# A state-space tower kernel: the batch loop rolled up, and half of an input load moved ahead in its queue

### What is the reference?

```python
proj = hidden_states @ W_in.T                      # hidden_states: layer norm of h
u, gate = jnp.split(proj, 2, axis=-1)              # 2048 channels each
u = silu(depthwise_conv(u, conv_w) + conv_b)       # 4 taps
dt, Bm, Cm = jnp.split(u @ Wx.T, [R, R + N], axis=-1)   # R = 64, N = 16
dt, Bm, Cm = rmsnorm(dt), rmsnorm(Bm), rmsnorm(Cm)
delta = softplus(dt @ Wdt.T + dt_bias)

def step(state, xs):
    d_t, B_t, C_t, u_t = xs
    state = exp(d_t[..., None] * A) * state + (d_t * u_t)[..., None] * B_t[:, None, :]
    return state, einsum('bdn,bn->bd', state, C_t)

y = (scan(step) + u * D_param) * silu(gate)
return y @ W_out.T
```

### What was edited?

The first six of the eight passes over the sequences become one hardware loop on every engine, with the sequence number in a register; the last two stay written out, as their flags differ. The Python conditions on b become constants for the loop. On SyncE the issue of the second half of the next xln moves: it stood in the last step of pair 6, behind that step's wait for the scanned output, its small loads (ssm_par, ssm_wdt, ssm_u) and the store of y; it now stands ahead of the step, right behind the issue of the first half. Its wait for the gate projection (g_mm) is the same.

```diff
@@ schedule (all compute engines)
                 step(1, pair + 1, lead(pair + 1, ahead_last), b, nxt=ahead, close=True, wo_k=split_wo(1, PAIRS - 1))
 
-            for b in range(BATCH):
-                sequence(b, b < BATCH - 1, b < BATCH - 2)
+            with eng.Fori(0, BATCH - 2) as b:
+                sequence(b, True, True)
+            sequence(BATCH - 2, True, False)
+            sequence(BATCH - 1, False, False)
 
@@ SyncE, step
             def step(s, ps, pi, next_w, next_small, x_b=None):
                 scanned(s, ps, next_small)
-                if x_b is not None:
-
-                    next_xln(x_b, 1)
                 if pi is not None:
                     projected(s, pi)
                     if x_b is not None:
@@ SyncE, sequence
                 step(0, pair, more, 0 if ahead_last else None, DT - 2)
                 if ahead_last:
                     next_xln(b + 2, 0)
+                    next_xln(b + 2, 1)
                 step(1, pair, more, 1 if ahead_last else None, DT - 1, b + 2 if ahead_last else None)
                 pair += 1
                 more = pair + LEAD if ahead_last else None
@@
-            for b in range(BATCH):
-                sequence(b, b < BATCH - 1, b < BATCH - 2)
+            with sp.Fori(0, BATCH - 2) as b:
+                sequence(b, True, True)
+            sequence(BATCH - 2, True, False)
+            sequence(BATCH - 1, False, False)
             for s in range(2):
                 sp.wait_ge(u_st[s], 16 * (PAIRS * BATCH + 1))
                 sp.wait_ge(y_st[s], 16 * (PAIRS * BATCH + 1))
```

### What does the profiler show before the change?

The page is one execution under the profiler, slowest core; times in us unless marked ns, Lnnn a source line. Parts: engine busy times, 40 slices in busy tenths (PEclk is TensorE's granted clock), DMA queues, the critical chain, the costliest instruction groups (busy, mean ns, idle before and its releaser), DMA issues. The chain is left out here.

```text
span 5045.5 us, 70953 instructions
## 1 busy us (share of the span) xinstructions
PE 4588.9 (91%) x22884; PEld 3571.0 (71%) x22884; DVE 4025.2 (80%) x3208; ACT 2670.2 (53%) x4795; POOL 3209.3 (64%) x1452
## 2 busy tenths in 40 slices
PE   8798999999999999999999999985555999998999
PEld 4476777777777677777777777764444888887998
DVE  7643999999999999999999999999996333334554
ACT  1243776777677677767777767775554111111111
POOL 1002998999899899999989989999995000000000
PEclk9998999999999999999999999996677999998999
DMA  8997344543633633553363363332113545552221
GB/s 290 348 334 287 140 140 159 195 140 140 217 137 140 238 121 136 179 197 132 136 232 140 140 214 140 140 110 92 33 31 89 159 141 141 150 150 89 83 79 71
DMA packets 387237, 785.58 MB, mean 156 GB/s; under 512 B 57649, under 2 KB 207953, under 8 KB 347634
## 3 DMA queue, kind: packets, MB, share of 16 engines
q1 hardware_dynamic: 377906, 750.60, 43.0%
q0 software_dynamic: 4608, 16.78, 1.2%
q10 hardware_dynamic: 4608, 16.78, 0.8%
HBM read 564.36 MB, written 219.69 MB: 155 GB/s over the span
## 5 line engine op out<-in xcount | busy, mean ns | idle before, releaser
L697 POOL TENSOR_TENSOR ssm_db<-ssm_du,ssm_b_all 128x1024 f32<-128x1024 f32 x1024 | 2408.5, 2385 | 52.0 <-POOL ssm_du L711 19.3
L1103 DVE TENSOR_TENSOR_SCAN ssm_da<-ssm_da,ssm_db 128x1024 f32<-128x1024 f32 x768 | 1753.4, 2283 | 46.2 <-ACT ssm_da L910 32.4
L753 PE MATMUL ssm_p_in<-early 128*128 128x512 f32 x5712 | 1447.9, 406 | 49.0 <-DMA early<-xln_scratch 27.1
L910 ACT ACTIVATE ssm_da<-ssm_delta,ssm_par 128x511 f32<-128x511 f32 x2048 | 1328.1, 680 | 0.0
L753 PEld LDWEIGHTS ssm_p_in<-early 128*128 128x128 f32 x5712 | 1066.5, 190 | 323.6 <-issue 76.9
L772 PE MATMUL ssm_p_y<-ssm_ident,ssm_h 128*128 128x128 f32 x8192 | 1098.0, 287 | 202.3 <-POOL ssm_h L704 176.4
L772 PEld LDWEIGHTS ssm_p_y<-ssm_ident,ssm_h 128*128 128x128 f32 x8192 | 991.7, 149 | 370.3 <-POOL ssm_h L704 232.4
L1113 DVE TENSOR_TENSOR ssm_h<-ssm_da,ssm_c_all 128x1024 f32<-128x1024 f32 x768 | 940.4, 1225 | 61.5 <-PE ssm_p_y L772 36.0
L704 POOL TENSOR_TENSOR ssm_h<-ssm_h,ssm_c_all 128x1024 f32<-128x1024 f32 x256 | 605.6, 2366 | 177.0 <-DVE ssm_h L1103 177.0
L1103 DVE TENSOR_TENSOR_SCAN ssm_h<-ssm_da,ssm_db 128x1024 f32<-128x1024 f32 x256 | 583.2, 2278 | 2.4 <-ACT ssm_da L910 2.4
L908 ACT COPY ssm_da<-ssm_reset 128x2 f32<-128x2 f32 x1024 | 168.0, 164 | 656.2 <-DVE ssm_h L1113 509.9
(11 more groups left out here) (140 smaller groups left out, 3739.0 us busy)
## 6 DMA issues: line engine op xcount, KB each, us to landing
early<-w_scratch SPq DMA_DIRECT2D x112, 2048.0 KB, 8.1
xln_scratch<-emb_xhl SPq DMA_DIRECT2D x32, 1024.0 KB, 4.9
early<-xln_scratch SPq DMA_DIRECT2D x64, 512.0 KB, 6.9
w_scratch<-early SPq DMA_DIRECT2D x16, 2048.0 KB
u_scratch<-ssm_u_new SPq DMA_DIRECT2D x128, 256.0 KB, 3.3
g_scratch<-ssm_g_new SPq DMA_DIRECT2D x128, 256.0 KB, 3.6
ssm_u<-u_scratch SPq DMA_DIRECT2D x128, 256.0 KB, 3.0
ssm_b_all<-bc_scratch SPq DMA_DIRECT2D x64, 512.0 KB, 8.0
```

The lines of the kernel that those rows point to most:

```text
L697: pool.tensor_tensor(db[:, j % DR], du[:, s:s + 1, :].to_broadcast([P, G, L]), b_all[:, G * j:G * j + G, :], ALU.mult).then_inc(db_ok, 1)
L753: mm = pe.matmul(bank[:].rearrange("p (t n) -> p t n", t=TT), w[:, s, a, at:at + P], xln[:, :, c, k, :], start=(k == 0 and n_ == 0), stop= ...
L910: a = nc.scalar.activation(da[:, j % 2, n_, 1:L], delta[:, s, 1:L], ACT.Exp, scale=par[:, s, G * j + n_:G * j + n_ + 1])
L1103: dve.tensor_tensor_scan(at.rearrange("p n l -> p (n l)"), da[:, j % 2].rearrange("p n l -> p (n l)"), db[:, j % DR].rearrange("p n l -> p ...
```

### How long did it take before?

| quantity | value |
|---|---|
| median of 3 runs | 5047.32 us |
| profiled execution: its time, its span | 5047.32 us, 5045.5 us |
| granted TensorE clock, mean | 0.956 |
| busy: PE, DVE, POOL, ACT | 91%, 80%, 64%, 53% of the span |
| busy in 2500 to 3020 us: PE, DVE, POOL, ACT | 494.70, 506.78, 483.67, 368.06 us of 520 |
| DVE scan L1103 waiting for ACT L910, 700 to 3400 us | 32.4 us, 12 times, longest 6.9 |
| PE L753 waiting for the xln load, 700 to 3400 us | 15.1 us, 6 times, longest 4.2 |
| PE L797 waiting for the load of ssm_par, 700 to 3400 us | 13.8 us, 6 times, longest 3.5 |
| queues q8 and q14, kind instruction | 59 packets, 0.97 MB; 56 packets, 0.46 MB |

### What was predicted before the run?

The prediction took VectorE's scans and products to bound the state-space stage, with spare time at the batch boundaries. It summed 5047 + 15 (moved load) + 5 (outer loop) = 5067 us, range 5044 to 5092.

### What happened to the run time?

Change in run time: +0.69%.

The changed kernel took 5081.59 us (median of 4 runs, 5077.85 to 5086.36) against 5046.85 us before on the same chip: slower by 0.69% (ratio 1.0069, 95% interval 1.0052 to 1.0088), or 34.7 us. The forecast was 5067 us.

What follows compares the result with a forecast made beforehand.

Steps and rivals of the forecast that it cites:

- the moved load: At six batch boundaries: ssm_par queued behind 4 MB delays the dt product and VectorE's scan, 2.5 us each, +15 us.
- the outer loop: Register work added to waits plus five far jumps back, estimated at 1 us a jump, +5 us.
- the far jump back of the outer loop: Five jumps back between passes over the sequences, estimated at 1 us each since the inner loop shows none on VectorE.
- the register work: Register work that the outer loop adds to waits; no size of its own, within the +5 us for the loop.
- The mechanism: At batch boundaries: ssm_par, behind xln's second half, lands with it, so the dt product starts 4.8 us late.
- the boundary used for the sum: Batch boundary where the gate's last matmuls end at 2956.8 us and VectorE's scan, 4.3 us idle, starts at 2981.3.
- the 2.9 us forecast for this boundary: Scan's delay at that boundary: dt product 4.8 us late, less the 1.9 us xln wait saved.
- the average wait of 2.5 us: TensorE's wait for xln's second half at a batch boundary, 2.5 us on average, which the moved load takes away.
- 5034: Strongest other way: ssm_par lands in about 2 us, xln wait goes (15 us), loop free, about 5034 us; faster 0.13.

Runs made afterwards that it cites:

- run 72: Not a follow-up run: in "over the whole run 72 instead of 59", 72 counts q8 packets of the changed kernel (5081.59 us), 59 those of the kernel before.

### Why was the prediction right in direction and wrong in its terms?

The prediction said slower, 5067 us within 5044 to 5092; the kernel took 5081.59 us. It put 15 us on the moved load and 5 us on the outer loop. Measured apart, the moved load cost nothing (ratio 0.9988) and the loop cost 0.52%, some 26 us. That the total lay in the range is in part luck: the term that was to bring three quarters of the loss brought none, and the small one was five times too small.

**Main cause: the far jump back of the outer loop (forecast 1 us each).** At each of the five jumps TensorE stands still for 5.3 us (26.7 us in all, and the trace shows nothing that it waits for), and VectorE, which bounds the stage, ends up 4.7, 4.8, 2.2, 4.4 and 7.0 us later. With the loop alone, the load in its old place, the kernel took 5075.12 us, 0.52% over before. With the outer loop on TensorE alone it took 5065.32 us, 0.37% over, and VectorE's shift across the jumps was nearly the whole loop's (21.6 us; 20.3 us with every engine looped, 23.1 us in the change). With two sequences in the loop's body, so two jumps instead of five, TensorE had two such stalls and the kernel took 5060.87 us. The prediction took the jump's price from the inner loop, which shows none on VectorE; that is the step that failed, as the inner loop is short.

The stall is followed by slow work. Behind each jump the granted TensorE clock stood at 1.2 GHz for 6.8 us, and the 24 xln matmuls took 7.9 to 8.3 us instead of 6.05 us at the first such place of the kernel before. So TensorE loses some 2 us more at each jump than it stands still. Which share of VectorE's shift this makes wasn't measured apart.

That the stall is a fetch of code is supported, not shown. From 560 to 800 us, deep in the inner loop, a single packet came on the queue that brings TensorE's code; in the 6 us around the first outer jump a packet came on that queue too, two more in the next 12 us, and over the whole run 72 instead of 59. The outer body is the code of six steps (two of them in the inner loop, four written out), the inner body that of two. The Trainium skill, "Advanced Engine Details and Errata", section "ISA Cache", gives just two lines of 16 KB to the fetched code (32 KB, on TensorE 128 KB). For TensorE the fetched packets agree with that line, 16,384 bytes each; those of q14 are 8,192 bytes. The same page, section "Control Flow Timing", has 51 to 108 ns for a branch. By that, an estimate for five jumps is half a microsecond; the trace has 5.3 us a jump, so it isn't the branch. What the 5.3 us consist of stays open: at the first jump one 16 KB packet started 2.2 us after TensorE's last matmul ended and took 1.1 us, and the first new matmul came 2.2 us after that.

**A gap in the inner loops (the register work was forecast as part of the same 5 us).** In the inner loop one of VectorE's products starts 0.2 us late in each turn of two steps, 40 times from 700 to 3450 us, which shifts the scans by 0.85 us a sequence, 4.3 us over the five sequences behind the first. It is absent when only TensorE or only ScalarE is looped. That the work on registers makes it isn't shown: with two sequences in the outer body it stands only in the first of them.

**The moved load (forecast +15 us).** Alone it took 5041.34 us, ratio 0.9988 (0.9978 to 0.9998), so it costs nothing. The mechanism was seen rightly: ssm_par, issued behind the second half of xln, lands 0.2 us behind it, and the dt product (TensorE's product of dt with Wdt for the next tile) starts 6.3 us after the copy of y (ScalarE's copy of the scanned output) instead of 3.1 us. The price was wrong, in two terms. At the boundary used for the sum the dt product was to start 7.7 us or more after the issue of ssm_par, and it started after 5.9 us. And the work from the dt product to the end of the xln matmuls, taken over as 11.5 us without the wait in its middle, took only 10.3 us: without the stop the 24 matmuls ran in 5.7 us, where the two pieces of before had taken 3.8 and 3.0 us. The 1.8 us and the 1.2 us make up the 2.9 us forecast for this boundary. Being in one queue was only a small part of the reason: with the small loads on ScalarE's queue ssm_par landed 0.7 us sooner, the dt product started at +6.9 us, and the kernel took 5044.89 us. Here full DMA engines delayed a small load on either queue.

Three of the prediction's numbers don't follow from its own terms, by little: 2970.5 less 2965.9 us is 4.6 us, not 4.8; 4.8 less the average wait of 2.5 us is 2.3 us a boundary, so 14 us and not 15; and 5047 less 15 is 5032 us, not 5034.

**Left open: the two together.** The two parts alone add up to about +22 us of shift at the end of the stage (28.1 and -6.3 us), the change has 31.9 us. Part of it stands at the batch boundaries: with both, the dt product starts 7.4 us after the copy of y, 1.1 us later than with the moved load alone, and the copy of the u projection 18.2 us after it, 1.3 us later, in the mean of six. Two things go with this in the traces. With SyncE looped, its four issues of a half of xln take 2.8 us instead of 2.5, and the second half and ssm_par behind it land 0.9 us later (6.9 instead of 6.0 us after the copy of y for ssm_par). And the granted TensorE clock stays at 1.2 GHz for 10.2 us at all six boundaries; with the moved load alone it does so at two, where the copy of the u projection starts at +18.0 us, and for 6.8 us at the other four, where it starts at +16.4 us. Why the issues take longer in the loop isn't shown. The timed differences to the kernel before (+29.6 and -4.2 us alone, +34.7 us together) leave about 10 us too, and the intervals are each some 10 us wide, so its size is not known well.

### What carries over to other kernels?

A loop that costs nothing around a short body says nothing of one around a long body: look in the DMA queues of kind instruction at whether more code is fetched, and price the far jump by the engine that has no slack behind it (here TensorE, 5.3 us of stillness and about 4.6 us of time each). Look at the clock behind a stall too: here the first matmuls after it ran at half the clock. If a long body must be looped, fewer passes with more in the body can cost less: two jumps instead of five took some 20 us off. A wait that is merely moved from one load to another within the same full stretch of DMA was worth about nothing here; compare the time from the last common event to the end of the chain, not the waits.

### What did the runs show of the hardware that was not expected?

- A jump back over the code of six steps stopped TensorE for 5.1 to 5.5 us, and ScalarE for about 5 us, with the loop on that engine alone as with all.
- After such a stop the granted TensorE clock stood at 1.2 GHz for 6.8 us at each of the five jumps of the changed kernel, and 24 matmuls took 7.9 to 8.3 us; they took 6.05 us at full clock.
- With the moved load alone, 8.5 KB (ssm_par) took 5.6 us from issue to landing while the DMA engines moved some 380 GB/s; on a queue shared only with ssm_wdt it took 4.9 us. Where the engines had room, it took 1.6 us.
- With VectorE in both loops one of its products started 0.2 us late in each turn of the inner loop; with the outer number a constant there was no such gap, and with two sequences in the outer body only the first had it. Its cause is open.
